# Attention and routed experts on eight cores: probabilities transposed in 64-row halves, a split last output, new instruction orders

## The edit

The nine turns of a pair are grouped in twos, and the last is alone. A group is transposed tile by tile, each tile in two instructions: its upper 64 rows into one bank of the ring, its lower 64 rows into the next bank, with 64 columns for each tile. A bank is copied out to every other 64 columns of the transposed tiles. For the last pair of heads, the output is summed and projected in two column halves, in separate PSUM tensors. All rows of x but one of eight tiles that ScalarE normalised remain where they were; the other of its two tiles goes to VectorE. ScalarE rounds the third part of the weights later, two weight loads are issued from its queue, and one more idle matmul of 512 columns stands ahead of the router. All four orders are new; in GpSimd's, indirect DMAs and scalings alternate otherwise.

```diff
-        TURNED = 9
-        turned = [sb(f"turned{s}", [P, BANK]) for s in range(TURNED)]
+        GROUPS = ((0, 1), (2, 3), (4, 5), (6, 7), (8,))
+        turned = [sb(f"turned{g}", [P, len(turns), BANK]) for g, turns in enumerate(GROUPS)]
...
-        DVE_TILES, ACT_TILES, POOL_TILES = (0, 1, 4, 5), (2, 6), (3, 7)
+        DVE_TILES, ACT_TILES, POOL_TILES = (0, 1, 4, 5, 6), (2,), (3, 7)
...
-            def turn(pair, n):
-                key = ("t", n, pair)
-                pe.wait_ge(scaled, max(SCALE_AT["z", of_block(s, turned_tile[0]), pair] for turned_tile in TURNS[n] for s in slots_of(turned_tile)))
-                empty(*key)
-                for b, (h, s, j) in enumerate(TURNS[n]):
+            def turn(pair, g):
+
+                keys = [("t", 2 * g + part, pair) for part in (UPPER, LOWER)]
+                pe.wait_ge(scaled, max(SCALE_AT["z", of_block(s, turned_tile[0]), pair] for turned_tile in TILES_OF[g] for s in slots_of(turned_tile)))
+                for key in keys:
+                    empty(*key)
+                for b, (h, s, j) in enumerate(TILES_OF[g]):
                     tile = probs_of(s, h)[:, j * P:(j + 1) * P] if j is not None else probs_of(s + 1, h)[:, (2 * s + 3) * P:(2 * s + 4) * P]
-                    last = nc.tensor.transpose(bank(*key)[:, b * P:(b + 1) * P], tile, ident[:, :])
-                last.then_inc(ring_full, 1)
+                    for part, key in enumerate(keys):
+                        rows = slice(part * HALF, (part + 1) * HALF)
+                        last = nc.tensor.transpose(bank(*key)[:, b * HALF:(b + 1) * HALF], tile[rows, :], ident[rows, rows])
+                        if b == len(TILES_OF[g]) - 1:
+                            last.then_inc(ring_full, 1)
...
             def leave_turned(pair, n):
-                leave(turned[n][:, :], "t", n, pair)
+                g, part = divmod(n, 2)
+                count = len(TILES_OF[g])
+                key = ("t", n, pair)
+                act.wait_ge(ring_full, full(*key))
+                to = turned[g][:, :, :].rearrange("p n (b two c) -> p (n b) two c", two=2, c=HALF)[:, :, part, :]
+                made = bank(*key)[:, 0:count * HALF].rearrange("p (b c) -> p b c", c=HALF)
+                nc.scalar.activation(to, made, ACT.Copy).then_inc(freed(*key)[0], 1)
...
+                if pair == LAST_PAIR:
+                    for n, cols in enumerate(OF_HALF):
+                        act.wait_ge(o_summed, pair + 1 + n)
+                        nc.scalar.activation(o_high[:, cols], LAST_O[n][:, cols], ACT.Copy).then_inc(o_copied, 1)
+                    return
...
+            def project_out_last(pair):
+                to, cols = scores[1], OF_HALF[1]
+                pe.wait_ge(o_lowered, pair + 2)
...
                 if kind == "lg":
+                    keep_busy(1, BANK)
                     route()
...
+            for n in range(2, 4):
+                load_weights(act, n)
...
-            normalise(0)
+            normalise()
...
-            normalise(1)
             high_x(0)
             high_x(1)
-            round_weights(2)
```

More of the change, by code:

```diff
@@ L34 @@
 TOP = 8
-PE_ORDER = """ka.0 kb.0 q.0 lg s3.0 v13 v12 v7 v6 v0 s2.0 v1 v14 v11 s1.0 v9 v10 rk s0.0 ka.1 ov v15 kb.1 v4 v5 v8 v2 t5.0 v3 t0.0 t1.0 t3.0 q.1 t2.0 a0.0 t4.0 t8.0 s3.1 t7.0 t6.0 gt a2.0 a1.0 s2.1 a3.0 a6.0 a5.0 a7.0 s1.1 a4.0 a8.0 s0.1 kb.2 xt0 q.2 ka.2 t5.1 t0.1 t3.1 t1.1 t2.1 t4.1 up0 t8.1 s3.2 a0.1 a4.1 a1.1 a2.1 a5.1 s2.2 t7.1 t6.1 dn0 s0.2 s1.2 o.0 q.3 kb.3 xt1 xt2 ka.3 t2.2 t0.2 up1 t4.2 t5.2 a3.1 a6.1 a7.1 a8.1 t8.2 t3.2 t1.2 s3.3 xt3 up2 dn1 up3 t7.2 s2.3 t6.2 dn2 o.1 s0.3 s1.3 a0.2 a4.2 a3.2 a2.2 a1.2 a6.2 a5.2 a7.2 a8.2 xt4 kb.4 q.4 t5.3 t0.3 t1.3 ka.4 t8.3 t4.3 up4 t3.3 t2.3 s3.4 a0.3 a4.3 t6.3 dn3 s2.4 t7.3 xt5 o.2 dn4 s1.4 s0.4 a5.3 a1.3 a6.3 a2.3 a3.3 a7.3 a8.3 xt6 ka.5 t0.4 t1.4 xt7 q.5 t3.4 t2.4 t5.4 kb.5 t8.4 t4.4 up5 s3.5 up6 up7 dn5 s2.5 t6.4 t7.4 xt8 a0.4 a6.4 a1.4 a2.4 a3.4 a4.4 s0.5 s1.5 xt9 xt10 dn6 up8 ka.6 kb.6 a5.4 a7.4 a8.4 t0.5 o.3 t4.5 t2.5 q.6 xt11 t5.5 dn7 t1.5 dn8 t8.5 up9 t3.5 up10 s3.6 up11 t6.5 dn9 dn10 s2.6 t7.5 dn11 o.4 a0.5 a2.5 s0.6 s1.6 a1.5 a4.5 a3.5 a6.5 a5.5 ka.7 kb.7 t3.6 t0.6 q.7 t4.6 t5.6 a7.5 a8.5 t8.6 t1.6 t2.6 s3.7 a0.6 a3.6 a1.6 s2.7 o.5 a5.6 t6.6 t7.6 s0.7 s1.7 a6.6 a4.6 a2.6 a7.6 a8.6 t0.7 t5.7 t2.7 t3.7 t1.7 o.6 t4.7 a0.7 a1.7 a4.7 a2.7 a3.7 a5.7 t6.7 t7.7 t8.7 a6.7 a7.7 a8.7 tc o.7"""
@@ L38 @@
-ACT_ORDER = """rw3 hka.0 hkb.0 hq.0 eg ve13 ve12 x31.0 ve7 ve0 ve6 x30.0 ve1 ve14 ve11 x21.0 ve9 x20.0 ve10 x10.0 x11.0 ve15 hkb.1 ve4 ve5 x1.0 ve8 ve2 e5.0 ve3 x0.0 e0.0 hka.1 hq.1 wr e4.0 x31.1 x30.1 e7.0 x21.1 ge x20.1 x11.1 c.0 x10.1 hq.2 hkb.2 e0.1 hka.2 e1.1 e2.1 e4.1 x0.1 x1.1 g0 x30.2 x31.2 x20.2 x21.2 e7.1 x1.2 x0.2 x11.2 hq.3 xe2 hka.3 hkb.3 x10.2 g1 e8.2 c.1 g2 ye1 g3 x31.3 x30.3 x21.3 x20.3 x10.3 x1.3 x11.3 c.2 x0.3 hkb.4 hq.4 e5.3 e0.3 hka.4 e8.3 e4.3 g4 x31.4 e7.3 x30.4 x20.4 x21.4 x10.4 x11.4 ye4 x0.4 hka.5 x1.4 xe7 hq.5 e2.4 c.3 hkb.5 e8.4 g5 g6 g7 x31.5 x30.5 x21.5 x20.5 xe8 xe9 x10.5 x0.5 x1.5 x11.5 g8 e0.5 hka.6 e4.5 c.4 xe11 hkb.6 ye7 hq.6 ye8 g9 e3.5 g10 g11 x30.6 x31.6 ye11 x20.6 x21.6 x1.6 x11.6 e7.5 x10.6 hka.7 e3.6 x0.6 hkb.7 hq.7 e4.6 e5.6 c.5 x30.7 x31.7 e2.6 x20.7 x21.7 e6.6 e7.6 x11.7 x0.7 x10.7 c.6 e5.7 e2.7 e3.7 e1.7 e4.7 x1.7 e6.7 e7.7 e8.7 c.7"""
@@ L39 @@
-DVE_ORDER = """mk lka.0 lkb.0 lq.0 gl sh m31.0 af m30.0 ch m21.0 m20.0 ci i3.0 m11.0 m10.0 of i2.0 og pl m1.0 i1.0 pm m0.0 lkb.1 i0.0 e1.0 e3.0 lq.1 lka.1 e8.0 e2.0 m31.1 m30.1 e6.0 i3.1 m21.1 m20.1 m10.1 i2.1 m11.1 m0.1 m1.1 w.0 xe0 i1.1 e5.1 e3.1 lq.2 lkb.2 lka.2 i0.1 e8.1 m30.2 m31.2 m20.2 m21.2 i3.2 e6.1 i2.2 m0.2 m1.2 m11.2 m10.2 ye0 i0.2 d.0 xe1 e2.2 e0.2 i1.2 e4.2 lq.3 lkb.3 e5.2 lka.3 e3.2 e1.2 m30.3 xe3 m31.3 w.1 e7.2 m20.3 m21.3 m0.3 e6.2 i3.3 m10.3 i2.3 m1.3 m11.3 ye2 d.1 i1.3 w.2 xe4 lkb.4 lq.4 e1.3 i0.3 lka.4 e3.3 e2.3 m31.4 m30.4 ye3 e6.3 m21.4 m20.4 d.2 i3.4 m11.4 i2.4 m0.4 xe5 m10.4 m1.4 xe6 e0.4 i1.4 e1.4 lka.5 e3.4 e5.4 lq.5 lkb.5 e4.4 i0.4 w.3 m31.5 m30.5 ye5 e6.4 m21.5 m20.5 e7.4 i3.5 i2.5 m10.5 m1.5 m0.5 m11.5 i0.5 i1.5 ye6 xe10 d.3 e2.5 lka.6 e5.5 w.4 e1.5 lq.6 e8.5 lkb.6 m30.6 m31.6 e6.5 ye9 ye10 m20.6 i3.6 m21.6 i2.6 m1.6 m11.6 m0.6 m10.6 i1.6 d.4 e0.6 i0.6 lq.7 lkb.7 lka.7 w.5 e1.6 m30.7 m31.7 e8.6 i3.7 m20.7 m21.7 i2.7 m0.7 m11.7 d.5 m10.7 i1.7 e0.7 w.6 m1.7 i0.7 d.6 cm w.7 ac d.7"""
@@ L40 @@
-POOL_ORDER = """ow lv3 lv2 rw4 lv4 rw5 lv5 z31.0 z30.0 z20.0 z21.0 z11.0 z10.0 st0 st1 z0.0 z1.0 st2 wl st3 rs st4 z30.1 z31.1 st5 z21.1 z20.1 st6 st7 z10.1 z11.1 st8 st9 z0.1 z1.1 st10 st11 z30.2 z31.2 z21.2 z20.2 z11.2 z10.2 z1.2 z0.2 z31.3 z30.3 z20.3 z21.3 z10.3 z11.3 gd0 z1.3 z0.3 gd1 gd2 z30.4 z31.4 z20.4 z21.4 gd3 gd4 z10.4 z11.4 gd5 z1.4 gd6 z0.4 z30.5 gd7 z31.5 z21.5 z20.5 gd8 z10.5 z11.5 gd9 z0.5 z1.5 gd10 z31.6 z30.6 z21.6 gb0 z20.6 gb1 gb2 z10.6 z11.6 gb3 gb4 gb5 z1.6 z0.6 gb6 gb7 z30.7 gb8 z31.7 z20.7 z21.7 gb9 z11.7 z10.7 gb10 gb11 z0.7 z1.7"""
+PE_ORDER = """ka.0 q.0 kb.0 lg s3.0 v3 v1 v2 s2.0 v12 v0 v6 v4 v8 rk v10 s1.0 s0.0 v5 ov v14 v15 v7 v13 ka.1 t1.0 kb.1 v9 t0.0 q.1 t2.0 a0.0 t4.0 s3.1 a2.0 a3.0 a1.0 a5.0 t3.0 s2.1 v11 a6.0 a4.0 s0.1 s1.1 gt q.2 ka.2 kb.2 t2.1 a7.0 t1.1 a8.0 t4.1 t0.1 s3.2 xt0 a0.1 a3.1 a2.1 s2.2 up0 a1.1 a4.1 t3.1 s1.2 s0.2 dn0 ka.3 kb.3 o.0 q.3 xt1 xt2 t0.2 up1 a6.1 t1.2 a5.1 a7.1 t2.2 a8.1 t4.2 s3.3 xt3 up2 o.1 dn1 s2.3 t3.2 a0.2 a2.2 a1.2 a5.2 s0.3 s1.3 xt4 dn2 q.4 up3 ka.4 a6.2 a4.2 a3.2 t2.3 kb.4 dn3 t0.3 a7.2 a8.2 t4.3 up4 t1.3 s3.4 t3.3 a0.3 a2.3 a4.3 a1.3 a3.3 s2.4 xt5 dn4 xt6 o.2 s0.4 s1.4 xt7 up5 q.5 ka.5 kb.5 t1.4 a6.3 a5.3 t2.4 a7.3 a8.3 t0.4 dn5 up6 t4.4 s3.5 t3.4 up7 o.3 xt8 s2.5 a0.4 a2.4 a1.4 a4.4 a3.4 a6.4 a5.4 s0.5 s1.5 xt9 dn6 up8 ka.6 kb.6 xt10 q.6 up9 t0.5 a7.4 a8.4 t2.5 dn7 t1.5 up10 t4.5 s3.6 xt11 dn8 up11 dn9 s2.6 dn10 dn11 a0.5 a4.5 a1.5 t3.5 s0.6 s1.6 a3.5 a2.5 a6.5 kb.7 o.4 q.7 ka.7 a5.5 t0.6 a7.5 t1.6 a8.5 t2.6 t4.6 s3.7 a0.6 a5.6 a4.6 t3.6 s2.7 a1.6 a3.6 a6.6 a7.6 s1.7 s0.7 a2.6 a8.6 o.5 t0.7 o.6 t1.7 a0.7 t2.7 a1.7 t4.7 a5.7 t3.7 a4.7 a2.7 a3.7 a6.7 a8.7 a7.7 tc o.7 ox.7"""
@@ new lines @@
+ACT_ORDER = """hka.0 hq.0 hkb.0 rw2 rw3 eg ve3 ve1 x30.0 ve2 x31.0 ve0 ve12 ve6 x20.0 ve4 x21.0 ve8 ve10 ve5 x11.0 ve14 ve15 ve7 ve13 x10.0 e2.0 e3.0 hka.1 ve9 hkb.1 e0.0 e1.0 hq.1 e4.0 x0.0 x1.0 x30.1 x31.1 e7.0 e6.0 x20.1 x21.1 wr x10.1 x11.1 hkb.2 ge e5.1 hka.2 e2.1 hq.2 e8.1 e9.1 c.0 x0.1 x1.1 e0.1 x30.2 x31.2 g0 x21.2 x20.2 x11.2 x0.2 x10.2 x1.2 xe1 hq.3 hkb.3 hka.3 g1 e4.2 e5.2 c.1 xe3 g2 x31.3 e7.2 x30.3 x20.3 x21.3 x11.3 x0.3 x10.3 x1.3 g3 e5.3 hka.4 hq.4 hkb.4 e0.3 c.2 e8.3 g4 e3.3 e6.3 x30.4 x31.4 xe5 x21.4 x20.4 x1.4 x0.4 x11.4 x10.4 g5 hka.5 e3.4 hkb.5 e5.4 c.3 e0.4 hq.5 ye5 g6 e6.4 e7.4 g7 x31.5 x30.5 x21.5 x20.5 x1.5 x0.5 x11.5 x10.5 g8 hq.6 g9 e1.5 hkb.6 hka.6 e5.5 ye7 e3.5 c.4 g10 e8.5 e9.5 xe11 g11 x30.6 x31.6 x21.6 ye11 x20.6 e7.5 x10.6 hkb.7 x11.6 hq.7 hka.7 x0.6 e2.6 e3.6 x1.6 e4.6 c.5 e8.6 e5.6 x31.7 x30.7 e6.6 e7.6 e9.6 x21.7 x20.7 x11.7 x1.7 c.6 x0.7 x10.7 e0.7 e2.7 e3.7 e5.7 e8.7 e7.7 e6.7 e9.7 c.7"""
@@ new lines @@
```

(91 more changed lines are left out.)

## The program it belongs to

```python
xn = _layernorm(x)                                    # x: 4 x 1024 x 128, f32
q, k, v = xn @ query_mat, xn @ key_mat, xn @ value_mat    # 16 heads of 64
w = softmax(where(causal, q k^T * 64 ** 0.5, -inf))
o = (w @ v) @ linear_m1
shared = gelu(xn @ ws1 + bs1) @ ws2 + bs2
aff = softmax(xn @ Wr + br)                           # 31 experts, top 3
routed = sum over chosen e of aff[e] * (gelu(xn @ We1[e] + Be1[e]) @ We2[e] + Be2[e])
out = x + o + shared + routed + xn
```

## Baseline

| what | before |
|---|---|
| median of three runs | 191.95 us (191.0 to 192.6) |
| the profiled execution | 192.26 us |
| span of its slowest core | 190.5 us (the cores: 187.1 to 190.5) |
| TensorE busy | 179.3 us (94%) |
| ScalarE, VectorE, GpSimd busy | 139.2, 135.8, 115.6 us |
| TensorE busy in 80 to 110, 110 to 140, 140 to 170, 170 to 191 us | 29.99, 30.00, 28.86, 15.82 us |
| share of the chain of waits | PE 56%, POOL 22%, DVE 6%, issue 6%, DMA 5% |
| granted TensorE clock after the first 20 us | 0.99 to 1.00 |

### Its profile

One profiled execution on the slowest core, in us unless ns is written; L12 is line 12 of the kernel. 1 busy time (PEld: TensorE's weight loads), 2 busy tenths in 40 slices (PEclk: granted clock), 3 DMA queues, 4 the chain that ended last, 5 costly groups with the idle time before them and its releaser, 6 DMA issues.

```text
span 190.5 us, 4143 instructions; the slowest of 8 cores (187.1 to 190.5 us)
## 1 busy us (share of the span) xinstructions
PE 179.3 (94%) x1481; PEld 138.8 (73%) x1481; DVE 135.8 (71%) x348; ACT 139.2 (73%) x305; POOL 115.6 (61%) x167
## 2 busy tenths in 40 slices
PE   6896899999989999999999999999999999988983
PEld 2574677876777778797897889878898767666761
DVE  3746999997757787786868769774494955765474
ACT  3555778976769988479897778898967978187640
POOL 8649608589988593302960786509960288889820
PEclk9997999999999999999999999999999999999999
DMA  5642999950001055122440513161222311110101
GB/s 142 135 169 67 382 178 286 214 186 28 14 28 45 28 165 158 67 75 94 120 160 0 151 59 97 31 191 29 83 64 105 107 36 43 45 28 15 31 14 55
DMA packets 9172, 18.69 MB, mean 98 GB/s; under 512 B 1728, under 2 KB 3680, under 8 KB 8896
## 3 DMA queue, kind: packets, MB, share of 16 engines
q1 hardware_dynamic: 7136, 14.93, 26.6%
q0 software_dynamic: 1296, 3.02, 5.5%
q10 hardware_dynamic: 720, 0.48, 0.8%
HBM read 11.87 MB, written 6.55 MB: 97 GB/s over the span
## 4 chain that ended last, share of the span: by engine, by line
PE 56%; POOL 22%; DVE 6%; issue 6%; DMA 5%; ACT 2%; SPq 1%; POOLq 0%; DVEq 0%; ACTq 0%
PE scores L683 13%; PE ring L694 12%; POOL probs L531 9%; PE o_ps L721 8%; POOL w_ring L562 6%; PE ring L790 6%; PE ring L803 5%; DMA w_raw<-wv 5%; POOL xs L546 3%; PE ring L777 3%; POOL probs L525 3%; DVE probs L1058 3%; PE scores L648 1%; PE scores L649 1%; PE scores L653 1%
## 5 line engine op out<-in xcount | busy, mean ns | idle before, releaser
L531 POOL TENSOR_SCALAR probs<-probs,row_inv 128x1024 f32<-128x1024 f32 (+3 forms) x64 | 49.1, 772 | 42.4 <-DVE row_inv L1063 40.6
L920 ACT ACTIVATE probs<-probs,neg_max 128x512 f32<-128x512 f32 (+3 forms) x64 | 52.4, 821 | 13.0 <-DVE neg_max L1058 13.0
L1058 DVE CUSTOM_DVE_ANT_0 probs<-scores,mask 128x256 f32<-128x256 f32 (+3 forms) x64 | 50.6, 820 | 15.0 <-PE scores L683 14.9
L694 PE MATMUL ring<-ident,probs 128*128 128x128 f32 x288 | 38.8, 276 | 1.6 <-POOL probs L531 1.3
L683 PE MATMUL scores<-k_parts,q_parts 64*128 64x512 f32 (+1 forms) x288 | 35.6, 377 | 3.6 <-DVE neg_max L1058 1.8
L694 PEld LDWEIGHTS ring<-ident,probs 128*128 128x128 f32 x288 | 32.0, 141 | 7.5 <-POOL probs L531 3.1
L721 PE MATMUL o_ps<-turned,v_all 128*64 128x256 f32 (+2 forms) x448 | 35.6, 308 | 0.0
L683 PEld LDWEIGHTS scores<-k_parts,q_parts 64*128 64x128 f32 x288 | 23.6, 187 | 12.2 <-DVE neg_max L1058 4.7
L721 PEld LDWEIGHTS o_ps<-turned,v_all 128*64 128x64 f32 x448 | 24.2, 137 | 11.2 <-issue 4.3
L1067 DVE COPY turned<-ring 128x512 f32<-128x512 f32 x37 | 24.9, 686 | 8.4 <-PE ring L694 7.9
L892 ACT ACTIVATE turned<-ring 128x512 f32<-128x512 f32 x35 | 19.7, 595 | 9.1 <-PE ring L694 9.0
(11 more groups left out here) (151 smaller groups left out, 272.9 us busy)
## 6 DMA issues: line engine op xcount, KB each, us to landing
w_ring<-w SPq DMA_DIRECT2D x7, 514.0 KB, 7.4
tokens<-xs SPq DMA_DIRECT2D x10, 256.0 KB, 3.5
xs<-w_ring SPq DMA_DIRECT2D x2, 1024.0 KB, 11.4
ys<-xn SPq DMA_DIRECT2D x7, 256.0 KB, 2.5
ys<-third_result SPq DMA_DIRECT2D x3, 256.0 KB, 4.2
xs<-w_ring SPq DMA_DIRECT2D x1, 640.0 KB, 14.7
w_raw<-wv SPq DMA_DIRECT2D x2, 256.0 KB, 9.8
w_raw<-wm SPq DMA_DIRECT2D x1, 512.0 KB, 5.9
```

Of the source, the lines that this page charges most:

```text
L531: nc.gpsimd.tensor_scalar(at, at, inv, 1.0, ALU.mult, ALU.mult).then_inc(scaled, 1)
L694: last = nc.tensor.transpose(bank(*key)[:, b * P:(b + 1) * P], tile, ident[:, :])
L920: nc.scalar.activation(at, at, ACT.Exp, bias=neg_max[:, pair % 2, i:i + 1], scale=-1.0, accum_out=row_sum[:, pair % 2, i:i + 1]).then_inc( ...
L1058: nc.vector.tensor_tensor_reduce(probs_of(s, h), score_bank(s, h), masks[s % 2][:, T - width:T], -1.0, -2 * NEG, ALU.add, ALU.min, neg_max ...
```

## Forecast, written ahead of the run

The prediction took TensorE as the limit in the middle of the run, over nine tenths busy. Transposes save 4 us, groups cost 1 us, start and end save 1 us: 4 us less, so 188.0 us, range 183.5 to 193.5.

## Measured

The kernel now needs 5.9% more time.

The change makes the kernel slower: 203.61 us, median of six runs, against 191.77 us for the kernel before on the same chips. The ratio is 1.059, with a 95% interval of 1.054 to 1.065.

A forecast was written before the change was run, and what follows sets the result against it.

The forecast's parts named there:

- A tile in two halves takes an estimated 83 ns instead of 109 ns: TensorE's 288 transposes: two 64-row halves run at once on different array halves, saving 26 ns each, 7.5 us of TensorE.
- 25 to 30 ns of those 83 ns don't depend on columns: Transpose halves: some 55 ns moving columns, plus 25 to 30 ns, shortened from about 40 ns for a score pair.
- Half of the 7.5 us saved counts, 4 us: TensorE has 56% of the chain and GpSimd holds 153 to 182 us, so near half the transpose saving counts.
- A group that takes two of three banks costs 1 us, with the tenth copy: Transposing groups: taking two of three banks at once and ten evictions a pair instead of nine costs 1 us.
- The halved last output saves 1 us, the start 0.3 us: End: about half of two output copies, 0.65 us, and a little of the sum; start: earlier rounding of x, 0.3 us.
- The other side that was named, loads that don't overlap, 198 us: Halves' weight loads don't overlap: a pair takes 150 ns, 12 us more, 6.6 us on the path; slower had chance 0.18.

## Review

### Why the prediction was wrong

The forecast was 188.0 us, within 183.5 to 193.5 us, by a cheaper transpose; measured were 203.61 us, 11.8 us more than before. The main cause is where the steps stand in the four lists once the turns (each the transposing of four tiles) are taken in groups of two, and not the price of any instruction. With whole tiles, single banks at a time and the same small parts at start and end, the new lists with their groups took 203.5 us and the lists and single turns of before 193.0 us: 10.5 of the 11.8 us. Small parts of 1.1 us and two banks at once with 2.4 us come on top, and the halves take 2.3 us off.

The 10.5 us hold more than the order. The ninth turn fills two banks with two tiles each, so there are ten copies a pair and not nine, and a group waits for the scalings of both its turns. In the old lists, rearranged for groups, these two cost some 3.7 us (207.6 us with them and the small parts, 202.8 us without any of these, and the small parts are 1.1 us); in the new lists their price wasn't measured. Nor is it shown that the new lists are bad ones for groups: with the rearranged old lists the change took 217.7 us, and with whole tiles and single banks 207.6 us, more than with the new lists both times.

Two things come with the new lists, whatever the tiles and banks. TensorE waits 6.4 to 6.7 us for GpSimd's scalings ahead of transposes, with halves, with whole tiles and with single banks alike, and waited 1.3 us before. And behind the gaps the clock can fall. The page after shows 12.4 us of idle time directly ahead of transposes, against 1.6 us before. With whole tiles and single banks about half of the 10.5 us is idle time (TensorE idles 15.9 us of the span, and 11.4 us in the kernel before with the small parts); in the rest TensorE is busy longer (185.2 against 179.7 us), which wasn't parted further.

Step by step:

- *A tile in two halves takes an estimated 83 ns instead of 109 ns.* Right: 81 ns, eight tiles in 0.65 us. The two row halves do overlap: a half's load is as long as a whole one's (139 against 141 ns) and the two halves move as many columns as the whole tile, so one after the other they would take over 109 ns. By the Trainium skill, "TensorEngine Tiling (Array Packing)", section "Key Properties", tiles of the array can load weights and multiply in parallel; the trace agrees, since 81 ns hold two loads and two matmuls.
- *25 to 30 ns of those 83 ns don't depend on columns, since a transpose's load is shorter than a score's.* The sum came out, but no run parts its two terms.
- *Half of the 7.5 us saved counts, 4 us.* Too much: with whole tiles put back into the change, all else kept, it took 205.9 us, 2.3 us more. Most of the rest became idle time, 22.9 us of the span against 17.3 us with whole tiles.
- *A group that takes two of three banks costs 1 us, with the tenth copy.* This is a step that failed: it was the only price for taking the turns in groups. Two banks at once cost about 2.4 us in the new lists (205.9 against 203.5 us, whole tiles), a difference that the noise nearly covers; the tenth copy with the common wait cost some 3.7 us in the old lists. In the rearranged old lists, going to two banks and halves cost 10.1 us (207.6 to 217.7 us). The waits fit: before, no wait of TensorE for a copy of transposed tiles shows, and in the change it waits 4.1 us for them.
- *The halved last output saves 1 us, the start 0.3 us.* The end is right, 0.9 us. The start is not: the parts of start and end alone made the kernel before 1.1 us slower (193.0 us, ratio 1.005).
- *The orders.* This is the step that failed most. The sum had no term for them, though the diff rewrites all four lists; it took the path's shares from the old lists (TensorE with 56% of the chain) and priced the change as if the same steps became shorter. In the kernel before, merely moving pairs of turns side by side, with the products and copies that follow them, cost 10.9 us (202.8 us). Putting GpSimd's old list into the change cost 9.6 us (213.2 us). Moving five of its DMAs made the waits for GpSimd 2.9 us shorter and others longer, with no gain (204.0 us).
- *The other side that was named, loads that don't overlap, 198 us.* It didn't happen. The time fell on that side for a reason that the prediction doesn't mention.

One part of the loss is a second effect of the gaps. Behind gaps of 2.7 and 3.6 us TensorE ran at a granted clock of 0.50. Filling four gaps with idle matmuls kept it at 1.00 and gave 200.1 us, so the half clock is about 3.5 of the 11.8 us, a part that lies within the losses told above and not on top of them. The Trainium skill, "TensorE: Matmul & The Clock Gate", section "What's actually happening", says that the throttled state is the default and that activity releases it; the traces agree so far as the clock fell behind gaps and stayed at 1.00 where matmuls filled them.

What stays open is which placement in the new lists makes the loss. It wasn't tried to put the two turns of a group apart in them, nor to give the ninth turn one bank. The kernel before with its turns moved side by side shows only that such moves can cost as much, and one way: a copy of expert results four exponentials later, a store later, GpSimd waiting 3.1 us, TensorE then waiting 3.0 us, and half clock behind it.

### What to carry to other kernels

When engines follow fixed lists, a diff that rewrites the lists needs a term of its own in the sum, and the widest one: here lists and groups cost over four times what the cheaper instruction gained (10.5 against 2.3 us). Read the idle time just ahead of the changed group beside its busy time: 10.1 us less of the one came with 10.8 us more of the other. Then read the engine's total: TensorE's busy time fell by 1.1 us only. A unit that takes two of three buffers at once needs its consumers to be free just then, and a gap on TensorE, here of 2.7 us, can be paid a second time in the clock.

### What the runs showed of the hardware

Transposes of 64 rows on the two row halves of the array overlap: 81 ns for two loads and two matmuls, where a load alone shows 139 ns from start to end. Gaps of 2.7 and 3.6 us were each followed by stretches of 3 to 5 us at a granted clock of 0.50, one of them at 58 us, in the middle of a run, with long stretches at 1.00 before and after. Such a gap need not bring the clock down: with whole tiles one of 2.7 us at the same place was followed by 1.00 from 58 to 64 us. With bf16 matmuls in four of the gaps, into a bank that the next transposes overwrite, the clock was 1.00 in stretches where it had been near 0.50, and the kernel took 3.5 us less.
